# Second attention: another order of the products in a slot, extra turns spread out, and the division of the outputs moved to the end

**Profiler page.** How to read it: one execution, slowest core, us unless ns; L and a number is a source line. 1 busy time by engine, 2 the same in 40 slices (tenths; PEclk the granted TensorE clock), 3 DMA queues, 4 the chain that set the end, 5 groups by cost and what they waited for, 6 DMA issues and landing times. The chain is left out here.

```text
span 1462.9 us, 32943 instructions
## 1 busy us (share of the span) xinstructions
PE 1405.0 (96%) x13801; PEld 588.6 (40%) x13801; DVE 1193.0 (82%) x1600; ACT 1080.7 (74%) x1898; POOL 103.2 (7%) x230
## 2 busy tenths in 40 slices
PE   8999999999888899999999999999999999999987
PEld 4778779444444223222222232222222322222244
DVE  5666675456568999999999999999999999999016
ACT  3231122422566799999999999999999999999972
POOL 0000000000684000000000000000000000000010
PEclk9999999999999799999999999999999999999998
DMA  8524200200110000000000000000000000000000
GB/s 274 199 91 162 109 1 1 83 28 0 45 35 3 17 2 2 2 2 2 2 2 2 1 2 2 2 1 2 2 2 1 2 2 2 2 2 2 2 2 15
DMA packets 30518, 40.35 MB, mean 28 GB/s; under 512 B 4705, under 2 KB 28066, under 8 KB 29602
## 3 DMA queue, kind: packets, MB, share of 16 engines
q1 hardware_dynamic: 30370, 38.25, 7.6%
HBM read 37.72 MB, written 0.52 MB: 26 GB/s over the span
## 5 line engine op out<-in xcount | busy, mean ns | idle before, releaser
L1798 ACT ACTIVATE probs<-banks 128x512 f32<-128x512 f32 (+1 forms) x1632 | 876.4, 633 | 30.7 <-PE banks L1698 25.2
L1840 DVE TENSOR_REDUCE x_cmax<-banks 128x2 f32<-128x986 f32 x780 | 859.6, 1176 | 11.8 <-PE banks L1713 10.1
L1731 PE MATMUL banks<-probs,v_nat 128*9 128x256 f32 x6464 | 511.4, 383 | 2.9 <-ACT probs L1798 0.9
L1698 PE MATMUL banks<-x_qb,kT 64*128 64x512 bf16 (+1 forms) x1632 | 324.1, 379 | 3.6 <-ACT probs L1798 3.6
L1713 PE MATMUL banks<-kT,x_qa 64*128 64x493 bf16 x1560 | 300.6, 382 | 6.2 <-DVE x_cmax L1840 5.5
L1713 PEld LDWEIGHTS banks<-kT,x_qa 64*128 64x128 bf16 x1560 | 75.1, 93 | 338.8 <-DVE x_cmax L1840 263.2
L1698 PEld LDWEIGHTS banks<-x_qb,kT 64*128 64x128 bf16 (+1 forms) x1632 | 144.1, 94 | 99.8 <-ACT probs L1798 45.2
L1731 PEld LDWEIGHTS banks<-probs,v_nat 128*9 128x9 f32 x6464 | 96.9, 88 | 206.9 <-issue 179.6
L758 ACT ACTIVATE a_pr<-a_ms,a_nmax 128x6404 f32<-128x6404 f32 x8 | 45.1, 5640 | 134.6 <-DVE a_nmax L628 134.6
L530 PE MATMUL banks<-a_pT,a_ctx 128*128 128x128 f32 (+1 forms) x816 | 109.8, 278 | 3.5 <-DVE a_pT L686 3.5
L686 DVE COPY a_pT<-banks 128x512 f32<-128x512 f32 (+1 forms) x104 | 69.0, 670 | 53.9 <-PE banks L489 53.8
(11 more groups left out here) (281 smaller groups left out, 878.9 us busy)
## 6 DMA issues: line engine op xcount, KB each, us to landing
a_ms<-in_fside_1xSxS_dram SPq DMA_DIRECT2D x6, 3202.0 KB, 10.4
a_ms<-in_fside_1xSxS_dram SPq DMA_DIRECT2D x12, 512.0 KB, 5.0
a_ctx<-in_ctx_dram SPq DMA_DIRECT2D x12, 256.0 KB, 5.5
p_chunk<-in_ctx_dram SPq DMA_DIRECT2D x12, 256.0 KB, 3.0
m_w<-in_L_ffn_w_gate_dram SPq DMA_DIRECT2D x15, 64.0 KB, 1.7
m_w<-in_L_ffn_w_up_dram SPq DMA_DIRECT2D x15, 64.0 KB, 2.1
m_w<-in_L_ffn_w_down_dram SPq DMA_DIRECT2D x15, 64.0 KB, 2.0
out_dram<-f_z SPq DMA_DIRECT2D x2, 256.0 KB, 2.3
```

The source lines that it names most:

```text
L1698: pe.matmul(bank[0:rows, :], kT[half, pair_of(u), kt * P:kt * P + rows], qb[half, u % 2, :], start=True, stop=True).then_inc(ring_ready, 1)
L1731: mm = pe.matmul(ps[ACC][at:at + HD + 1, first:first + n], vn[0:rows, kt, 2 * pair_of(u) + h, :], probs[0:rows, (u * KT + kt) % PB, h, fir ...
L1798: nc.scalar.activation(probs[0:rows, tile % PB, h, :], bank_of(item)[0:rows, :], ACT.Exp).then_inc(ring_done, 1)
L1840: nc.vector.tensor_reduce(cmax[:, u % 2, job // PIECES, job % PIECES, :], big[:, M_BANK + 2 * (n % 2):M_BANK + 2 * (n % 2) + 2, 0:PN], AX_ ...
```

**Starting point.**

| what | before |
| --- | --- |
| time, median of 3 runs | 1465.74 us |
| profiled execution, its own time | 1464.62 us |
| its span | 1462.9 us |
| PE / DVE / ACT / POOL busy, share of the span | 96% / 82% / 74% / 7% |
| from 600 to 1300 us: PE / DVE / ACT busy | 98 to 100% / 98 to 99% / 96 to 98% in each 100 us |
| granted TensorE clock from 600 to 1400 us | 1.00 |
| one maximum of a slot (L1840), mean | 1.176 us, x780 |
| one exponential (L1798), mean | 0.633 us, x1632 |
| division of a unit's outputs (L1823, L1824), 700 to 1400 us, mean | 0.195 us and 0.225 us |
| addition of a unit's output halves on POOL (L1658), same stretch, mean | 0.345 us |

**Computes.**

```python
qh = (q @ Wq.T + bq).reshape(B, Nq, H, D).transpose(0, 2, 1, 3)     # Nq 1024, H 16, D 8
kh = (k @ Wk.T + bk).reshape(B, Nkv, H, D).transpose(0, 2, 1, 3)    # Nkv 6404
vh = (v @ Wv.T + bv).reshape(B, Nkv, H, D).transpose(0, 2, 1, 3)
attn = softmax(einsum('bhqd,bhkd->bhqk', qh, kh) * scale, axis=-1)
out = einsum('bhqk,bhkd->bhqd', attn, vh).transpose(0, 2, 1, 3).reshape(B, Nq, C)
return out @ Wo.T + bo
```

**Patch.** In a slot the products for the maxima are issued first, then the extra turns, then the products with the values, then the scores. The turn of the outputs moves from key tile 6 to 17, that of `qa` from 10 to 32; that of `qb` stays at 49. GpSimd adds the halves of a unit's sums and outputs straight into `total` and `on`, in two instructions; VectorE divides none of them among its maxima, but the first eight units at once, the next six at once, and the last two one by one, all behind its last maximum. GpSimd adds `bo` to `x` ahead of the last two units' sums and not behind them.

```diff
-    KEPT_AFTER, O_BEFORE, QA_BEFORE = 2, 6, 10
+    KEPT_AFTER, O_BEFORE, QA_BEFORE = 2, 17, 32
...
-        osum = sb("x_osum", [P, QT, 2, HD + 1])
-        rtotal = sb("x_rtotal", [P, QT, 2])
+        total = sb("x_total", [P, ST, HEADS])
...
             def sum_output(u):
                 pool.wait_ge(ring_done, output_at(u) + 1)
-                wait(pool, o_done, u)
-                nc.gpsimd.tensor_tensor(osum[:, :, :, :], o[:, :, 0, :, 0:HD + 1], o[:, :, 1, :, 0:HD + 1], ALU.add
-                                        ).then_inc(o_summed, 1)
+                link.add(nc.gpsimd.tensor_tensor(
+                    total[:, tiles_of(u), heads_of(u)].unsqueeze(3), o[:, :, 0, :, HD:HD + 1], o[:, :, 1, :, HD:HD + 1],
+                    ALU.add))
+                link.add(nc.gpsimd.tensor_tensor(on[:, tiles_of(u), heads_of(u), :], o[:, :, 0, :, 0:HD],
+                                                 o[:, :, 1, :, 0:HD], ALU.add))
+                link.sync()
+                pool.sem_inc(o_summed, 1)
...
-            for u in range(UNITS - 2, UNITS):
-                sum_output(u)
             pool.wait_ge(g["last"].loaded, 16 * g["last"].LOADS)
             nc.gpsimd.tensor_tensor(g["x"][:, :, :], g["x"][:, :, :],
                                     g["last"].bo[:, :, :].to_broadcast([P, ST, D]), ALU.add).then_inc(bo_added, 1)
+            for u in range(UNITS - 2, UNITS):
+                sum_output(u)
...
                 scored = 0 <= su < UNITS and kt < KT
+                if mu < UNITS:
+                    for h in (1, 0):
+                        product(mu, job, h)
                 if scored and has_output(su) and kt == O_BEFORE:
                     turn_output(su - 1)
                 ...
-                if mu < UNITS:
-                    for h in (1, 0):
-                        product(mu, job, h)
-                if scored:
-                    for h in range(2):
-                        score(su, kt, h)
                 behind = slot - SCORES_AT - LAG
                 if behind >= 0:
                     wu, step = behind // SLOTS, behind % SLOTS
                     ...
                         weigh(wu, step // 2, 0, BANK)
+                if scored:
+                    for h in range(2):
+                        score(su, kt, h)
...
-            def outputs(u):
-                dve.wait_ge(o_summed, u + 1)
-                link(nc.vector.reciprocal(rtotal[:, :, :], osum[:, :, :, HD:HD + 1].rearrange("p t h o -> p t (h o)")))
-                nc.vector.tensor_tensor(
-                    on[:, tiles_of(u), 2 * pair_of(u):2 * pair_of(u) + 2, :], osum[:, :, :, 0:HD],
-                    rtotal[:, :, :].unsqueeze(3).to_broadcast([P, QT, 2, HD]), ALU.mult).then_inc(o_done, 1)
+            def outputs(units, tiles, heads):
+                dve.wait_ge(o_summed, units)
+                at, sums = total[:, tiles, heads], on[:, tiles, heads, :]
+                link(nc.vector.reciprocal(at, at))
+                nc.vector.tensor_tensor(sums, sums, at.unsqueeze(3).to_broadcast(list(sums.shape)), ALU.mult
+                                        ).then_inc(o_done, 1)
...
-                    if job == OUTPUT_AT and u >= 3:
-                        outputs(u - 3)
...
-            for u in range(UNITS - 3, UNITS):
-                outputs(u)
+            outputs(HP, slice(0, QT), slice(0, HEADS))
+            outputs(UNITS - 2, slice(QT, ST), slice(0, heads_of(UNITS - 2).start))
+            for u in range(UNITS - 2, UNITS):
+                outputs(u + 1, tiles_of(u), heads_of(u))
```

More of the change, by code:

```diff
@@ L1590, in tiles_of, with heads_of @@
             return slice((u // HP) * QT, (u // HP + 1) * QT)
+        def heads_of(u):
+            return slice(2 * pair_of(u), 2 * pair_of(u) + 2)
         def has_output(u):
@@ L1832, in _ @@
             nc.vector.memset(ps[ACC][:, :], 0.0).then_inc(acc_zeroed, 1)
-            OUTPUT_AT = SCORES_AT + O_BEFORE + 6
             for u in range(1, UNITS):
```

**Forecast.** The prediction took VectorE and TensorE together as the bound: about 0.75 us in each of 15 units (11 us) plus about 1.4 us at the end, 12.4 us off 1465.7, about 1453.5 us, range 1445 to 1462 us.

**Effect.** The edit cost 0.52% of the run time.

The changed kernel takes 1473.74 us (median of 8 runs, 1468.69 to 1474.18) against 1465.32 us for the kernel before beside it (8 runs): a ratio of 1.0052, 95% interval 1.0037 to 1.0067. It is slower by half a per cent, where I had forecast 1453.5 us. The profiled execution took 1473.15 us, with a span of 1471.4 us.

The account below looks back on a forecast made before the run.

Parts of the forecast that it names:

- VectorE's division inside the maxima: In each unit's maxima on VectorE: taking the division out saves 0.37 us a unit on the bounding engine.
- The turns, set apart: TensorE's three turns a unit, behind the products and apart: half of VectorE's idle time goes, 0.3 to 0.5 us a unit.
- The estimate of 0.6 us of work in hand: At the two sets of maxima banks: they hold some 0.6 us of work, so can cover one turn each.
- The new order only helps: In a slot on TensorE: scores waiting for a ring bank have the products with values ahead of them; no separate size given.
- 11 us off for 15 units: Over 15 units: division and idle time together save about 0.75 us in each, 11 us.
- The products of a slot stay the same: In each slot: the products are unchanged, so its 1.09 us should stay too.
- The strongest way to the other side: TensorE's shape switches within slots cost 0.03 us more in 780 slots, 23 us, giving 1476 us; slower by over 0.5%: 0.09.
- The end of the attention gets 1.4 us shorter: At the last multiply: GpSimd's bias addition moves away, its sums become two instructions; about 1.4 us less.

**Why the prediction was wrong.**

The change made the kernel 8.4 us slower (1473.74 against 1465.32 us) because the new order in a slot delays the handover of the accumulators between units: the PSUM bank in which a unit's products with the values add up, which ScalarE must copy out (to `x_oT`) before TensorE may write the next unit's into it. With the old order put back and the rest of the change kept, the kernel took 1458.07 us; the new order alone, in the kernel before, took 1478.24 us. The main cause is one wait: TensorE stands still for 0.47 us in each of the 14 middle units (all but the first and the last of the 16; none before) and 1.54 us in the last (0.25 before), until ScalarE has made that copy, and at four of the 14 stops and the last one its clock falls to the half. With the copy moved one key tile earlier and nothing else touched, the kernel took 1459.61 us, and in the middle units and the last the clock stayed at full speed.

| kernel | middle unit, clock held | middle units with the half clock | time |
| --- | --- | --- | --- |
| before | 58.59 us | 0 | 1465 us |
| late division alone | 58.21 us | 0 | 1462.83 us |
| late division, spread turns, old order | 58.02 us | 0 | 1458.07 us |
| new order alone | 59.12 us | 3 | 1478.24 us |
| all (the change) | 58.55 us | 4 | 1473.74 us |
| all, copy one tile earlier | 58.18 us | 0 | 1459.61 us |
| before, copy one tile later | 59.33 us | 3 | 1485.12 us |

Step by step:

- *VectorE's division inside the maxima is on the bounding engine and worth 0.37 us a unit.* Right for a unit that divides. Moved alone, it shortened a middle unit from 58.59 to 58.21 us. But the kernel before divides in 13 of the 15 units that were counted, so it is 4.8 us and not 15 times 0.37. (The forecast's own terms also add up to 1453.3 and not 1453.5, which changes nothing.)
- *The turns, set apart, let the two sets of maxima banks cover them: 0.3 to 0.5 us a unit.* Half right, and too large. With the old order, spreading the turns cut VectorE's idle time from 0.65 to 0.33 us a unit, as forecast, but the unit went from 58.21 to 58.02 us only, 0.19 us. That the banks cover a turn which stands behind the products is not borne out: with the new order and the early copy VectorE still waits 0.33 and 0.21 us at two of the three turns. The estimate of 0.6 us of work in hand is shown by no run.
- *The new order only helps, since scores that wait for a bank of the ring have the products with values ahead of them.* This is the step that failed: the handover was put at nothing. I followed the order through an ordinary slot, where it is harmless, and not through the one slot in 52 in which a unit ends. There ScalarE's program has the copy of the accumulators behind the exponentials of key tile 2. Putting the last products (0.96 us from their start to the next matmul) ahead of that tile's scores delays those exponentials, the copy behind them, and the next unit's products, which wait for the copy. A unit whose clock held lost 58.55 - 58.02 = 0.53 us by it, which took back the gains of the two steps above (0.57 us). The clock came on top: four middle units of about 60.03 us, 1.48 us above the others, are 5.9 us. The last unit was 3.9 us longer than before, by the longer wait and some 7 us at the half clock; with the copy one tile earlier 2.8 us of that went, and the cause of the other 1.1 us was not isolated. The prediction had no term for the clock or the last unit, and took 11 us off for 15 units where the middle ones gave none.
- *The products of a slot stay the same.* Right, in an ordinary slot: TensorE starts its products every 1.08 us in the changed kernel and in the one with the late division and the old order, where it doesn't wait. With the copy moved early the new order costs 58.18 - 58.02 = 0.16 us a unit, about as much as TensorE's wait for a ring bank grew (0.44 us, 0.26 with the old order), so nothing is left for the ordinary slots. The strongest way to the other side that I named, a dearer switch between shapes in every slot, didn't happen. Its 1476 us lies near the measured time by luck: the side was right and the reason another.
- *The end of the attention gets 1.4 us shorter.* Right: the multiply takes 0.23 us where it had been 2.12 us beside GpSimd's addition of the bias, and with GpSimd's sums as two instructions the reciprocal ahead of it starts 0.19 us later behind the last turn of outputs. From the last reciprocal to the end it is 1.6 us less, in one execution of each kernel. That stretch also varies with the clock: with the old order put back it took 46.3 us, though the multiply took 0.23 us there too.

A sum that would have held goes through the handover. The copy began 0.12 us behind the last products before and 1.40 us behind after, 1.28 us later. Before, the copy ended at 957.19 and the products that need it started at 958.07, 0.88 us behind; after, they started 0.14 us behind it (961.95, 962.09). So 0.74 us of the delay was covered, and 1.28 - 0.74 = 0.54 us was not, which is what a unit lost.

What stays open is why the half clock comes in four of the 14 middle units. The same wait stands in all 14. In the kernel before with the copy one key tile later the wait was longer (0.68 us), and it brought the half clock in three of them.

**What to carry to other kernels.**

When the order of calls in a software-pipelined loop is changed, follow it through the slot in which a tile or unit ends, and write down for each buffer handed over who reads it last and what stands ahead of that read in the reader's own program. An order that is free in 51 slots of 52 can put two more instructions of the copying engine (here two exponentials, 1.08 us) between the last write and the copy. If such a reorder is wanted, move the copy along with it: one number (`KEPT_AFTER`) was worth 14 us here. And where TensorE is among the bounds, price a stop of half a microsecond above its own length: here each cost 0.53 us, and four of 14 cost 1.48 us more through the clock.

**What the runs showed of the hardware.**

- A stop of TensorE of 0.27 + 0.47 us within 1.4 us was followed by the 1.2 GHz level (granted clock 0.50) in four of 14 middle units, at 1.48 us a time; a stop of 0.44 us alone was followed by it in none of 14. With the new order alone it was three of 14 (0.27 + 0.47 us), with the late copy three of 14 (0.26 + 0.68 us). In all ten of these places the fall began between 0.04 us before and 0.33 us behind the end of the stop for the copy. The stops that no fall followed were as long.
- GpSimd and VectorE delayed each other where both worked from SBUF. A multiply of 128x64 took 2.12 us beside GpSimd's addition of the bias, in all three traces in which the two meet, and 0.23 us in the four in which they don't. In the changed kernel a larger one (128x384) took 2.38 us beside the same addition, ending 0.4 us after it, while one of 128x512 with only short GpSimd instructions beside it took 0.69 us; GpSimd's cast that started behind that one took 0.63 us, where its like takes 0.22. The Trainium skill, "SBUF — State Buffer", section "SBUF: two separate sides", says that a VectorE operation with two SBUF inputs and a GpSimd operation take turns for a shared pair of ports, the later one blocked until the first has ended. The trace agrees, in the timeline of the kernel before:

```profile
1416.46 2.35 POOL L1670 TENSOR_TENSOR x_sb<-x_sb,f_bo 128x1024 f32<-128x1024 f32 x1
...
1416.78 2.12 DVE L1824 TENSOR_TENSOR o_nat<-x_osum,x_rtotal 128x64 f32<-128x64 f32 x1
```

and in those of VectorE and of GpSimd in the changed kernel:

```profile
1362.52 0.69 DVE L1833 TENSOR_TENSOR o_nat<-o_nat,x_total 128x512 f32<-128x512 f32 x1
...
1364.60 2.38 DVE L1833 TENSOR_TENSOR o_nat<-o_nat,x_total 128x384 f32<-128x384 f32 x1
```

```profile
1362.67 0.63 POOL L1654 CAST q_nat<-x_mleft 128x8 bf16<-128x8 f32 x1
...
1364.21 2.36 POOL L1674 TENSOR_TENSOR x_sb<-x_sb,f_bo 128x1024 f32<-128x1024 f32 x1 [0.18 <-POOL o_nat L1662]
```
